# Quads 1 to 3 behind V's return, roots of eight operations, logits reordered, and the changes to scan inputs and slot weights, in one kernel of six layers

**Trace summary.** How to read it: one execution, slowest core, us unless ns; L and a number is a source line. 1 busy time by engine, 2 the same in 40 slices (tenths; PEclk the granted TensorE clock), 3 DMA queues, 4 the chain that set the end, 5 groups by cost and what they waited for, 6 DMA issues and landing times.

```text
span 493.9 us, 7344 instructions
## 1 busy us (share of the span) xinstructions
PE 346.7 (70%) x2753; PEld 253.0 (51%) x2753; DVE 203.4 (41%) x498; ACT 111.9 (23%) x243; POOL 91.3 (18%) x141
## 2 busy tenths in 40 slices
PE   7923782676676656665685896898794359999990
PEld 7813561444444323332243453565674259998990
DVE  1800588561101100101023759999978331222113
ACT  1101230122111100000020358366704012211210
POOL 4040681020000000007000000200022303434220
PEclk8975898699989987878887999899897569999996
DMA  9999207207999999999990100000001597899914
GB/s 263 429 424 419 49 1 313 105 3 298 424 428 428 427 429 426 429 431 426 429 255 17 36 1 1 0 2 0 0 1 62 163 288 248 263 284 240 265 41 123
DMA packets 26025, 109.57 MB, mean 222 GB/s; under 512 B 5584, under 2 KB 17296, under 8 KB 21776
## 3 DMA queue, kind: packets, MB, share of 16 engines
q1 hardware_dynamic: 20744, 103.94, 56.7%
q0 software_dynamic: 1536, 3.15, 2.3%
q10 hardware_dynamic: 3720, 2.15, 1.6%
HBM read 104.06 MB, written 4.28 MB: 219 GB/s over the span
## 4 chain that ended last, share of the span: by engine, by line
PE 38%; DMA 27%; DVE 19%; ACT 6%; issue 5%; SPq 3%; POOL 1%; ACTq 1%; DVEq 0%; POOLq 0%
DMA ring<-in_w1q_dram 7%; PE ps L1524 7%; DMA ys_dram<-ar 7%; DMA ring<-rows_in,ring 5%; DMA v_dram<-ring 5%; DVE ring L1012 5%; PE ps L1345 5%; PE ps L1536 4%; PE ps L1359 4%; DVE ring L1005 3%; PE ps L1176 2%; SPq L340 2%; PE ps L1453 1%; PE ps L1392 1%; DMA ring<-in_patches_dram 1%
## 5 line engine op out<-in xcount | busy, mean ns | idle before, releaser
L1359 PE MATMUL ps<-ring,ar 128*32 128x192 f32 x768 | 42.1, 377 | 24.9 <-ACT ar L621 16.5
L1345 PE MATMUL ps<-ring,ar 128*32 128x384 f32 x384 | 42.1, 578 | 16.9 <-DMA ring<-in_w1q_dram 15.0
L1359 PEld LDWEIGHTS ps<-ring,ar 128*32 128x32 f32 x768 | 30.7, 125 | 33.6 <-DMA ring<-in_w2q_dram 16.0
L1524 PE MATMUL ps<-ring 128*128 128x128 f32 x384 | 46.6, 279 | 0.0
L1524 PEld LDWEIGHTS ps<-ring 128*128 128x128 f32 x384 | 45.4, 196 | 0.0
L940 DVE TENSOR_TENSOR ar<-ps,b 128x384 f32<-128x384 f32 x16 | 8.9, 557 | 69.0 <-PE ps L1349 69.0
L1453 PE MATMUL ps<-ring,cst 128*128 128x288 f32 x96 | 28.1, 442 | 9.1 <-DVE ring L1018 9.1
L1536 PE MATMUL ps<-ring 128*128 128x192 f32 x192 | 33.7, 326 | 0.0
L1345 PEld LDWEIGHTS ps<-ring,ar 128*32 128x32 f32 x384 | 14.5, 122 | 35.1 <-issue 35.0
L1536 PEld LDWEIGHTS ps<-ring 128*128 128x128 f32 x192 | 30.9, 190 | 0.0
L619 ACT ACTIVATE ar<-ps 128x384 f32<-128x384 f32 x16 | 7.8, 490 | 101.1 <-PE ps L1345 101.1
(11 more groups left out here) (255 smaller groups left out, 548.4 us busy)
## 6 DMA issues: line engine op xcount, KB each, us to landing
ring<-in_w1q_dram SPq DMA_DIRECT2D x16, 2304.0 KB, 25.4
ring<-in_w2q_dram SPq DMA_DIRECT2D x16, 2304.0 KB, 28.7
ring<-in_f_dram SPq DMA_DIRECT2D x32, 576.0 KB, 7.1
ring<-in_patches_dram SPq DMA_DIRECT2D x5, 384.0 KB, 7.3
ring<-in_scan_w_dram SPq DMA_DIRECT2D x1, 1531.5 KB, 24.0
ys_dram<-ar SPq DMA_DIRECT2D x64, 12.0 KB, 25.4
rows_in<-ring SPq DMA_DIRECT2D x2, 480.0 KB, 3.5
hw<-in_half_w_dram SPq DMA_DIRECT2D x1, 840.0 KB, 7.1
```

The lines of the kernel that those rows point to most:

```text
L1345: ins = mm(ps[s % 2][32 * j:32 * j + 32, 0:NFT * 128], XSq[s % 2][:, a, c, :], w1s[s][:, a, c, fh * NFT * 128:(fh + 1) * NFT * 128], start ...
L1359: ins = mm(ps[4 + s % 2][32 * q:32 * q + 32, 0:D], hg[:, t, g0:g0 + 2, :].rearrange("p g b -> p (g b)"), w2s[s][:, q, fh * NFT + t, :], st ...
L1524: ins = mm(ps[bank + 2 * (b % 2)][:, c * 128:(c + 1) * 128], f1s[b][:, k, f * 128:(f + 1) * 128], slT[b % 2][:, k, :], start=(k == 0), sto ...
```

**Timings so far.**

- time, median of three runs: 495.72 us (494.64 to 496.59)
- profiled execution, its own time: 495.72 us
- its span: 493.9 us
- TensorE matmul busy: 346.7 us (70%)
- VectorE busy: 203.4 us (41%)
- ScalarE busy: 111.9 us (23%)
- GpSimd busy: 91.3 us (18%)
- DMA: 109.57 MB, mean 222 GB/s
- chain that ended last: PE 38%, DMA 27%, DVE 19%, ACT 6%, issue 5%

**Reference program.**

```python
h = patches(x) @ W_proj.T + b_proj                       # 576 tokens of 192, from 768 pixels
h = h + layernorm(attention(layernorm(h)))               # 12 heads of 16, softmax over 36 tokens
# soft mixture of experts: 64 experts, one slot each, hidden width 768
xn = l2norm(layernorm(h)); logits = xn @ (scale * l2norm(phi))
d = softmax(logits, over tokens); c = softmax(logits, over slots)
xs = einsum("bmd,bmn->bnd", xn, d)
h = h + einsum("bnd,bmn->bmd", gelu(xs @ w1 + b1) @ w2 + b2, c)
# selective scan, 192 channels, 16 states
x, z = silu(dwconv4(in_proj(layernorm(h))))
dtr, Bm, Cm = x_proj(x); delta = softplus(dtr @ dt_w.T + 2 * dt_b)
s_t = exp(delta * A) * s_(t-1) + delta * Bm * x;  y = sum_n(s_t * Cm) + x * D_param
h = h + concat(y, z) @ out_proj.T
# routed layer: 8 experts, the best 2 for each token
tokens = layernorm(h) * g + b; gates = top2(softmax(tokens @ router))
h = h + sum_e gates_e * (silu(tokens @ w1_e) @ w2_e)
```

**Change tried.**

- SyncE waits for both groups of V to be back before it asks for quads 1 to 3; patches are laid out by tile, so each partition's part of a transfer is one run; the transfer of phi goes ahead of that of the patch weights, and phi's squares are summed ahead of the embedding.
- The inverse root takes eight linked VectorE operations instead of ten, with other constants: one linear step and one cubic step in place of three.
- The logits: all five tiles are transposed first, then slot logits of both halves, then token logits; there are 12 dummy matmuls ahead of them.
- Scan layer: the convolution of the third x channel runs on TensorE with diagonal matrices, and projections of z move behind; ScalarE takes the absolute value right from PSUM and also begins the logarithm's polynomial; B's four rows are spread and saved first, then C's, and the scan input waits for B's alone.
- Routed layer: weights of slots 1 to 3 are asked for once the rows of slots 0 and 1 are there; dummy matmuls stand ahead of and behind the list of places.

```diff
-RSQRT_GUESS = float(0x5F3759DF)
+RSQRT_GUESS, RSQRT_FIRST, RSQRT_GAIN = float(0x5F1FFFF9), 2.38924456, 0.703952253
+RSQRT_R = (0.375 * RSQRT_GAIN) ** 0.5
+RSQRT_CUBIC = (RSQRT_R * RSQRT_GAIN ** 2, -1.25 * RSQRT_GAIN / RSQRT_R, 1.875 * RSQRT_GAIN)
...
-        pat = ring[3][:, 0:KP * TP].rearrange("p (k t) -> p k t", k=KP)
+        pat = ring[3][:, 0:KP * TP].rearrange("p (t k m) -> p t k m", t=TT, k=KP)
         wpa = ring[3][:, KP * TP:KP * (TP + D)].rearrange("p (k d) -> p k d", k=KP)
...
         negA = slot1(CC * NS)
+        x_raw = sp[2][:, CC - 1, :].rearrange("p (b l) -> p b l", b=HALF)
+        x_diag = [ring[0][:, 1536 + 128 * n:1536 + 128 * (n + 1)] for n in range(TAPS)]
+        dt_bias2 = mxs[:, 3, 0:CC]
         assert o1[0] <= 2 * W1N
...
         NUNIT = (NS // NG) * CC
+
+        def spread_of(n):
+
+            return n // NG % 2, NG * (n // (2 * NG)) + n % NG
+
         PADS = 10
...
             for t in range(TT):
-                sp_.dma_start(pat[:, :, 128 * t:128 * (t + 1)], patches[:, :, 128 * t:128 * (t + 1)]).then_inc(patch_loaded[t], 16)
+                sp_.dma_start(pat[:, t, :, :], patches[:, t, :, :]).then_inc(patch_loaded[t], 16)
                 if t == 0:
...
             for s in range(RING):
+                if s == 1:
+                    sp_.wait_ge(vc_loaded[1], 48)
                 if s == RING - 1:
...
             for b in range(NB):
+                if b == 1:
+                    sp_.wait_ge(slx_loaded[0], 16)
+                    sp_.wait_ge(slx_loaded[1], 16)
                 for _ in load_weights(b, b):
...
                     gp.wait_ge(ys_done, NQ - 3 if n == 0 else NQ - 2)
-                e = DTR + (n % 2) * NS + n // 2
+                e = DTR + NS * spread_of(n)[0] + spread_of(n)[1]
                 ins = nc.gpsimd.tensor_copy(sel[n].rearrange("p (b d) -> p b d", b=2), ident[:, e:XD + e + 1:XD].rearrange("p (b a) -> p b a", a=1).to_broadcast([128, 2, 64]))
...
             phis = slice(W_PHI, W_PHI + NE)
+            act.dma_start(phin[:, :, :], half_w[:, :, phis]).then_inc(phi_loaded, 16)
             act.dma_start(wpa, w_patch).then_inc(w_patch_loaded, 16)
-            act.dma_start(phin[:, :, :], half_w[:, :, phis]).then_inc(phi_loaded, 16)
             act.dma_start(col[:, :], cols).then_inc(col_loaded, 16)
...
             for t in range(TT):
-                save_tile(TT, t, (5, 6, 7, 4, 5)[t])
+                save_tile(TT, t, (4, 5, 6, 7, 3)[t])
             for half in range(2):
...
-            for c in range(CC):
+            act.wait_ge(in_done, CC)
+            A(x_raw, ps[CC - 1][:, 0:TH].rearrange("p (b l) -> p b l", b=HALF), ACT.Copy).then_inc(x_saved, 1)
+            for c in range(CC - 1):
                 act.wait_ge(conv_ready, c + 1)
                 A(u[:, c, :, :], u[:, c, :, :], ACT.Silu).then_inc(u_ready, 1)
-                if c >= 1:
-                    save_z(c - 1)
+                if c == 0:
+                    save_z(0)
+            act.wait_ge(x_convolved, 1)
+            A(u[:, CC - 1, :, :], ps[CC - 1][:, 0:TH].rearrange("p (b l) -> p b l", b=HALF), ACT.Silu).then_inc(u_ready, 1)
             act.wait_ge(xd_done, 1)
...
             A(xd[0:2 * XD], ps[6][0:2 * XD, 0:TH], ACT.Copy).then_inc(xd_saved, 1)
-            save_z(CC - 1)
             A(rs[1][:, 0:1], ones[:, 0:1], ACT.Exp)
...
+            act.wait_ge(diag_ready, 1)
             for c in range(CC):
-                act.wait_ge(sp_t, c + 1)
-                A(sp[1][:, c, :], sp[0][:, c, :], ACT.Abs).then_inc(sp_act, 1)
+                act.wait_ge(dt_done, c + 1)
+                A(sp[1][:, c, :], ps[c][:, 0:TH], ACT.Abs, bias=dt_bias2[:, c:c + 1]).then_inc(sp_act, 1)
             act.wait_ge(sp_act, CC)
-            for cs in (slice(0, 1), slice(1, CC)):
+            pieces = (slice(0, 1), slice(1, CC))
+            for n, cs in enumerate(pieces):
                 A(sp[1][:, cs, :], sp[1][:, cs, :], ACT.Exp, scale=-1.0).then_inc(e_ready, 1)
-            for n, cs in enumerate((slice(0, 1), slice(1, CC))):
                 act.wait_ge(e_ready, n + 1)
+                A(sp[2][:, cs, :], sp[1][:, cs, :], ACT.Identity, scale=LOG1P[0], bias=col[:, K_L1:K_L1 + 1]).then_inc(q_ready, 1)
+            for n, cs in enumerate(pieces):
                 A(delta[:, cs, :], sp[1][:, cs, :], ACT.Ln, bias=1.0).then_inc(ln_ready, 1)
...
                     act.wait_ge(bc_done, n + 1)
-                    A((Bb if n % 2 == 0 else Cb)[:, n // 2, :], ps[6 + n % 2][:, 0:TH], ACT.Copy).then_inc(bc_saved, 1)
+                    A((Bb, Cb)[spread_of(n)[0]][:, spread_of(n)[1], :], ps[6 + n % 2][:, 0:TH], ACT.Copy).then_inc(bc_saved, 1)
                     bc[0] += 1
...
                 if k == 1:
+                    for n in range(1, CC):
+                        save_z(n)
                     save_bc(2 * NG)
...
                 link(V.tensor_scalar(y.bitcast(mybir.dt.int32), z.bitcast(mybir.dt.int32), -0.5, RSQRT_GUESS, MULT, ADD))
-                for _ in range(3):
-                    link(V.tensor_tensor(t, y, y, MULT))
-                    link(V.scalar_tensor_tensor(out=t, in0=t, scalar=-0.5, in1=z, op0=MULT, op1=MULT))
-                    link(V.scalar_tensor_tensor(out=y, in0=t, scalar=1.5, in1=y, op0=ADD, op1=MULT))
+                link(V.tensor_tensor(t, y, y, MULT))
+                link(V.scalar_tensor_tensor(out=t, in0=t, scalar=-1.0, in1=z, op0=MULT, op1=MULT))
+                link(V.scalar_tensor_tensor(out=y, in0=t, scalar=RSQRT_FIRST, in1=y, op0=ADD, op1=MULT))
+                link(V.tensor_tensor(t, y, y, MULT))
+                link(V.scalar_tensor_tensor(out=t, in0=t, scalar=RSQRT_CUBIC[0], in1=z, op0=MULT, op1=MULT))
+                link(V.scalar_tensor_tensor(out=t, in0=t, scalar=RSQRT_CUBIC[1], in1=t, op0=ADD, op1=MULT))
+                link(V.scalar_tensor_tensor(out=y, in0=t, scalar=RSQRT_CUBIC[2], in1=y, op0=ADD, op1=MULT))
...
             for n in range(CC * TAPS):
-                ins = V.tensor_scalar(zdiag[n], ident, col[:, K_CZ + n:K_CZ + n + 1], None, MULT)
+                V.tensor_scalar(zdiag[n], ident, col[:, K_CZ + n:K_CZ + n + 1], None, MULT)
+            V.tensor_tensor(dt_bias2, col[:, K_DT:K_DT + CC], col[:, K_DT:K_DT + CC], ADD)
+            for n in range(TAPS):
+                ins = V.tensor_scalar(x_diag[n], ident, col[:, K_CX + TAPS * (CC - 1) + n:K_CX + TAPS * (CC - 1) + n + 1], None, MULT)
             ins.then_inc(diag_ready, 1)
...
-            for c in range(CC):
+            for c in range(CC - 1):
                 dve.wait_ge(in_done, c + 1)
...
             for c in range(CC):
-                dve.wait_ge(dt_done, c + 1)
-                bias = col[:, K_DT + c:K_DT + c + 1]
-                V.tensor_scalar(sp[0][:, c, :], ps[c][:, 0:TH], bias, bias, ADD, ADD).then_inc(sp_t, 1)
-
-            def softplus(n, cs):
-
-
-                t, e, p, small, d = sp[0][:, cs, :], sp[1][:, cs, :], sp[2][:, cs, :], du[:, cs, :], delta[:, cs, :]
-                dve.wait_ge(e_ready, n + 1)
-                link(V.tensor_scalar(p, e, LOG1P[0], None, MULT))
-                for k in LOG1P[1:]:
+                dve.wait_ge(sp_act, c + 1)
+                V.tensor_scalar(sp[0][:, c, :], ps[c][:, 0:TH], dt_bias2[:, c:c + 1], 0.0, ADD, MAX).then_inc(sp_t, 1)
+            pieces = (slice(0, 1), slice(1, CC))
+
+            def small_log(n):
+
+
+                e, p, small = (x[:, pieces[n], :] for x in (sp[1], sp[2], du))
+                dve.wait_ge(q_ready, n + 1)
+                link(V.tensor_tensor(p, p, e, MULT))
+                for k in LOG1P[2:]:
                     link(V.scalar_tensor_tensor(out=p, in0=p, scalar=k, in1=e, op0=ADD, op1=MULT))
                 link(V.tensor_scalar(small, e, LOG1P_MAX, None, ALU.is_lt))
+
+            def softplus(n):
+
+                cs = pieces[n]
+                t, p, small, d = sp[0][:, cs, :], sp[2][:, cs, :], du[:, cs, :], delta[:, cs, :]
                 dve.wait_ge(ln_ready, n + 1)
                 link(V.copy_predicated(d, small.bitcast(mybir.dt.uint32), p))
-                V.scalar_tensor_tensor(out=d, in0=t, scalar=0.0, in1=d, op0=MAX, op1=ADD).then_inc(delta_ready, 1)
+                V.tensor_tensor(d, t, d, ADD).then_inc(delta_ready, 1)
                 dve.wait_ge(delta_ready, n + 1)
...
-            softplus(0, slice(0, 1))
-            softplus(1, slice(1, CC))
+            small_log(0)
+            small_log(1)
+            dve.wait_ge(sp_t, CC)
+            softplus(0)
+            softplus(1)
             def weigh_input(k):
...
                 g, c = k // CC, k % CC
-                dve.wait_ge(bc_saved, 2 * NG * (g + 1))
+                dve.wait_ge(bc_saved, 2 * NG * g + NG)
                 V.tensor_tensor(dBu[k % 2].rearrange("p (n t) -> p n t", n=NG), Bb[:, NG * g:NG * (g + 1), :], du[:, c:c + 1, :].to_broadcast([128, NG, TH]), MULT).then_inc(dBu_ready, 1)
...
                     dve.wait_ge(h_used, k - 1)
+                dve.wait_ge(bc_saved, 2 * NG * (g + 1))
```

(77 more changed lines are left out.)

**Forecast.** Three stages in turn were taken to bound the kernel: waits on single transfers, weight streaming through 64 experts, then VectorE and TensorE chains. Terms summed to -31.5 us, cut to -30 for later slot weights: 466 us, range 457 to 476.

**Outcome.** The kernel now needs 5.1% less time.

| | before | after |
|---|---|---|
| median | 496.15 us (494.64 to 497.88) | 470.90 us (468.23 to 474.07) |
| ratio, 95% interval | | 0.9493 (0.942 to 0.9565) |
| profiled execution, its time and span | 495.72, 493.9 us | 474.07, 472.2 us |

A forecast was written before the change was run, and what follows sets the result against it.

The forecast's parts named there:

- V's trip through DRAM: Ahead of the experts: first store from 20.60 us to some 6, second from 5.00 to about 3, together -16 us.
- the patches' packing: Patch loads at the kernel's start: packing of patches gives -0.5 us.
- the first gather of rows in the routed layer: Routed layer: 8.79 us beside four slots' weights, should take 4 behind one slot's, -4.5 us.
- The logits: Ahead of the experts: slot logits of both halves before token logits, at a fuller clock than the 2.18 us, -2 us.
- the roots: Seven roots on the path, each losing two linked operations of 0.17 to 0.2 us: -2.5 us.
- convolution on TensorE and fewer dummies: Scan layer: third x channel goes to TensorE, dummy matmuls of 0.86 us between projections go, -2.5 us.
- scan input: Before first scan: no wait for C's rows, begins 3 us earlier, less about 0.5 for two ScalarE operations, -2.5 us.
- the dummy matmuls of the list stage: List stage ahead of the routed layer's gathers: fillers give -1 us.
- The forecast's way to a slower kernel: Last 92 us: rearranged fillers leave TensorE at half clock, adding about 50 us, for 516 us; slower: 0.02.

**Why the prediction was right.**

The forecast was 466 us, from a sum of -31.5 us cut to -30; it came to 470.9, -25.2. Direction, range and main cause held, several terms did not.

**V's trip through DRAM was the main cause, as forecast.** The forecast said that the first store of V, 20.60 us in a queue with three quads, would take about 6 with quad 0 alone, and the second about 3 instead of 5: -16 us. The first store took 4.75 us, the second 2.00. The whole change without SyncE's one wait took 491.2 us, ratio 0.9866 to before; with it 0.9493. So the wait is worth 18.5 us of the 25.2 in this company, and in the traces the attention projection's last matmul starts at 59.7 us instead of 78.3, 18.5 earlier too. Nothing of it was given back later: the stretch of the experts takes 157.5 us with the wait and 157.6 without; quads 1 and 2, asked for at 36 us instead of 11, and quad 3, at 57 instead of 76, were resident before the first expert matmul at 88.
**A step that missed: the patches' packing (one run of 3,072 bytes for each partition instead of six of 512) was taken for half a microsecond.** It gives nothing in the embedding: the embedding's last matmul starts at 19.3 us in the whole change and at 18.8 with the wait and the packing alone, where it started at 18.1 before. In the whole change the patch weights, behind phi now, land 5.8 us after issue instead of 4.0, and the chain goes through them. But with the wait for V alone the kernel took 484.3 us (0.9761), with wait and packing 479.1 (0.9656). With the packing the DMA engines move 402 GB/s instead of 307 between 6 and 12 us, SyncE needs 2.1 us instead of 5.5 for four of the five issues and asks for quad 0 at 5.8 us instead of 10.4, and the store then takes 4.70 us instead of 6.96. TensorE is idle for 1.4 us instead of 3.7 before the second group of tokens, and its granted clock is 1.00 instead of 0.50 between 30 and 36 us: 4.2 us for that group's matmuls instead of 7.0. In the traces attention ends 4.5 us earlier, 2.8 of it in these matmuls. The Trainium skill, "TensorE: Matmul & The Clock Gate", section "What's actually happening", says that the array is throttled by default and activity releases it; the trace agrees, with 0.50 behind the longer gap. That the length of the gap alone decides is not shown.

**A step that missed: the first gather of rows in the routed layer, -4.5 us.** The weights of slots 1 to 3 are held back for it, and the gather did fall, from 8.79 to 3.19 us. But the forecast took the stage behind it for TensorE's alone, and only shaved its sum from 31.5 to 30 for the later weights. Each slot wants 1,152 KB of weights and moves 192 KB of rows in the 4.85 us that TensorE needs for it, 284 GB/s, and the slices of the stage show 246 to 281. By these two figures it lives on the lead that the first weights give. In the changed kernel slot 1's weights are asked for 7.5 us after slot 0's, instead of 1.6, and TensorE waits eight times for weights, 3.7 us in all, with shorter stops between. From the first gather asked for to the last row written it is 96.0 us with the hold-back and 93.6 with it undone; over all traces here it is 92.8 to 94.1 in the four kernels without it and 96.0 to 98.7 in the three with it that load all the bytes. The kernel took 470.2 us without it, 470.9 with it. With half of the weight bytes from slot 4 on it took 467.9. The term of 4.5 us was worth nothing, and by the traces it was a loss of about 2.

**The logits: a gain that comes and goes with the clock.** For the logits and the roots ahead of the experts about -2.8 was forecast, by a fuller clock among other things, and the two traces show -2.1: from attention's last matmul to the first expert matmul 28.6 us instead of 30.7. But all five kernels that have the new logits run the same code here, and their traces show 27.5, 28.6, 29.0, 31.4 and 31.4 us; the three with the old logits show 30.7, 31.1 and 31.1. In the two of 31.4 TensorE's granted clock falls 18.6 us behind attention's last matmul, in the whole change 24 us behind it, though up to there these three kernels have the same instructions. The stretch from 20 us behind that matmul on, in the whole change and then in the kernel whose scan inputs wait for B and C (start and end, length, busy time of PE, PEld, DVE, ACT and POOL, then PEclk, DMA share, GB/s):

```profile
79.70:82.20 2.50, 1.40 (x11) 0.63 (x9) 1.27 (x4) 0.00 (x0) 0.00 (x0) 1.00 0.00 0
```

```profile
79.80:82.30 2.50, 2.50 (x10) 0.88 (x8) 0.00 (x0) 0.00 (x0) 0.00 (x0) 0.50 0.00 0
```

So the size of this gain is not settled by one trace. What decides when the clock falls was not tried.

**Terms that were too large.** The scan layer up to the first scan: convolution on TensorE and fewer dummies -2.5, scan input -2.5, roots -0.8; together -5.8 forecast, -3.3 measured (37.5 us in each of the four traces with all of this, 40.8 to 41.7 in the three without). Up to the layer's first projection (L1392 before, L1431 after) it gained 0.8 us, the 0.8 that were forecast for two roots. From there to the end of the projection that gives B and C (L1461) it gained 1.3 of the 2.5. The dummy matmuls (L1166) went, but TensorE's convolution of 2.1 us (L1449) stands in the chain in their place, with one projection of z (L1431) between the matmuls of L1461. Before, then after:

```profile
280.07 6.04 PE ps L1392 x48
286.11 1.05 PE ps L1166 x2
287.65 0.86 PE ps L1166 x2
```

```profile
260.14 4.10 PE ps L1431 x32
264.24 2.09 PE ps L1449 x8
266.33 0.97 PE ps L1461 x4
267.30 1.12 PE ps L1431 x8
268.43 0.66 PE ps L1461 x2
```

From the end of that projection to the first scan it gained 1.2 us of the 2.5. With each scan input made to wait for C as well, the first scan came 2.4 us later, so the start on B alone is worth 2.4 of the 3 us that were forecast, and the other steps there, such as ScalarE's two more operations and B and C no longer spread in pairs, cost 1.2 together, not 0.5. Which of them did was not tried.

From the last scan to the first gather the gain was 1.3 us, with 1 forecast for the dummy matmuls of the list stage and 0.4 for a root.

**The forecast's way to a slower kernel did not happen.** It was that the rearranged dummy matmuls leave TensorE at half clock in the last 92 us, for 516 us in all (78 us of work at 1.7 times the duration add 55 us and not 50, so its own terms give 521). TensorE's granted clock was 1.00 from 366 to 456 us.

**What stays open.** The stretch of the experts differs by 1.7 us between the two traces; over all kernels here it lies between 155.5 and 157.6 us, with no part of the change to go with it, and was not looked into. Nor were the roots and the logits' order run by themselves.

**What to carry to other kernels.**

A small store that a chain waits for shares the DMA engines with all bulk loads already asked for, whoever issued them. Hold bulk loads that are not needed soon until the round trip is over, but only where the bytes held back have slack: compare the bytes of a step over its time with the rate that the trace shows. Holding back 9 MB of expert weights (quads 1 and 2) cost nothing, as they landed 26 us before the first expert matmul even so; holding back 3.5 MB in a stage that wants 284 GB/s and gets 246 to 281 took back all that it gave.

**What the runs showed of the hardware.**

- Two parts of a change can be worth more together than apart. Attention's last matmul started at 78.5 us before, at 63.9 with the wait alone, at 78.3 with all but the wait, at 59.4 with wait and packing. Of the 4.5 us between the second and the last, 2.8 stand in matmuls that ran at a granted clock of 0.50 behind an idle gap of 3.7 us and at 1.00 behind one of 1.4. (By the times, the wait alone gave 2.4%, all else alone 1.3%, both 5.1%; the intervals of about 1% each way leave the surplus open.)
- With the patches in rows of 512 bytes the DMA engines moved 307 GB/s between 6 and 12 us, with rows of 3,072 bytes 402. SyncE's issues of four such transfers took 5.5 and 2.1 us, so the other loads began earlier with the longer rows and were not the same in the two stretches.
- The granted clock can fall at different points of the same work. Three kernels that differ only behind the logits had it fall to 0.50 at 18.6, 18.6 and 24 us behind attention's last matmul, and their first expert matmul came 31.4, 31.4 and 28.6 us behind it.
